# A graph attention layer and a quantised FFN on one core: WO's splits, the layer clears, the softplus and a table load at other places

**Trace summary.** One profiled execution on the slowest core, in us unless ns is written; L12 is line 12 of the kernel. 1 busy time (PEld: TensorE's weight loads), 2 busy tenths in 40 slices (PEclk: granted clock), 3 DMA queues, 4 the chain that ended last, 5 costly groups with the idle time before them and its releaser, 6 DMA issues.

```text
span 373.1 us, 5229 instructions
## 1 busy us (share of the span) xinstructions
PE 333.3 (89%) x1879; PEld 301.0 (81%) x1880; DVE 264.8 (71%) x490; ACT 175.4 (47%) x287; POOL 175.9 (47%) x171
## 2 busy tenths in 40 slices
PE   0689999999999999999998999999944989998961
PEld 0689998889999999999998899999934778885520
DVE  4999799684495869689955677678723434788675
ACT  1872342524443545543355879777834524304300
POOL 4559776676777673003771554534644340001112
PEclk9999999999999999999999999999978899999988
DMA  7885725645627457634336121233310110000004
GB/s 237 264 334 170 241 98 169 197 146 167 227 59 244 124 183 260 228 109 156 124 112 197 44 79 37 83 100 98 99 57 1 57 58 0 2 0 0 2 0 169
DMA packets 19080, 46.01 MB, mean 123 GB/s; under 512 B 4096, under 2 KB 9072, under 8 KB 19056
## 3 DMA queue, kind: packets, MB, share of 16 engines
q1 hardware_dynamic: 13296, 36.33, 30.2%
q10 hardware_dynamic: 3552, 6.95, 5.4%
q0 software_dynamic: 2208, 2.42, 2.3%
HBM read 38.58 MB, written 3.96 MB: 114 GB/s over the span
## 4 chain that ended last, share of the span: by engine, by line
PE 79%; DVE 9%; ACT 3%; POOL 3%; DMA 1%; issue 1%; ACTq 1%; SPq 0%; DVEq 0%
PE psum L458 22%; PE psum L459 22%; PE psum L460 22%; PE psum L597 5%; PE psum L714 2%; POOL w_lo L369 2%; PE psum L562 2%; PE psum L563 2%; DMA rows<-x_rows 1%; DVE pT_lo L1188 1%; DVE ffn_out L1305 1%; POOL probs L423 1%; ACTq L790 1%; DVE probs L1044 1%; DVE rows L1314 1%
## 5 line engine op out<-in xcount | busy, mean ns | idle before, releaser
L458 PE MATMUL psum<-xT_hi,w_hi 128*128 128x384 f32 x192 | 64.9, 338 | 2.6 <-POOL w_lo L369 1.5
L751 ACT ACTIVATE w_hi<-raw 128x1024 fp32r<-128x1024 f32 x56 | 58.7, 1054 | 15.7 <-PE psum L460 15.0
L460 PE MATMUL psum<-xT_hi,w_lo 128*128 128x384 f32 x192 | 64.5, 336 | 0.0
L459 PE MATMUL psum<-xT_lo,w_hi 128*128 128x384 f32 x192 | 64.5, 336 | 0.0
L397 POOL DMA_INDIRECT layer<-staged x48 | 53.6, 1116 | 23.1 <-issue 11.6
L948 DVE TENSOR_TENSOR w_lo<-raw,w_hi 128x1024 fp32r<-128x1024 f32 x38 | 50.5, 1336 | 10.2 <-ACT w_hi L751 9.9
L423 POOL TENSOR_SCALAR probs<-probs,row_inv 128x384 f32<-128x384 f32 x48 | 27.3, 586 | 56.3 <-DVE row_inv L1053 56.3
L369 POOL TENSOR_TENSOR w_lo<-raw,w_hi 128x1024 fp32r<-128x1024 f32 x18 | 46.7, 2603 | 13.0 <-ACT w_hi L751 10.8
L458 PE MATMUL psum<-yT_hi,w_hi 128*128 128x384 f32 x128 | 43.3, 338 | 1.0 <-DVE k_lo L1102 1.0
L460 PE MATMUL psum<-yT_hi,w_lo 128*128 128x384 f32 x128 | 43.0, 336 | 0.0
L459 PE MATMUL psum<-yT_lo,w_hi 128*128 128x384 f32 x128 | 43.0, 336 | 0.0
(11 more groups left out here) (175 smaller groups left out, 708.4 us busy)
## 6 DMA issues: line engine op xcount, KB each, us to landing
raw<-weights SPq DMA_DIRECT2D x56, 512.0 KB, 3.5
ffn_raw<-w_gate_up ACTq DMA_DIRECT2D x6, 512.0 KB, 4.5
layer<-picked ACTq DMA_DIRECT2D x3, 576.0 KB, 8.1
rows<-x_rows SPq DMA_DIRECT2D x6, 256.0 KB, 4.5
k_hi<-k_hi SPq DMA_DIRECT2D x16, 96.0 KB, 3.5
k_lo<-k_lo SPq DMA_DIRECT2D x16, 96.0 KB, 3.5
ffn_raw<-w_down ACTq DMA_DIRECT2D x4, 352.0 KB, 5.2
out_rows<-rows SPq DMA_DIRECT2D x5, 256.0 KB, 2.1
```

The costliest lines, as they stand in the source:

```text
L458: pe.matmul(out_ap, a_hi, b_hi, start=first, stop=False)
L459: pe.matmul(out_ap, a_hi, b_lo, start=False, stop=False)
L460: return pe.matmul(out_ap, a_lo, b_hi, start=False, stop=last)
L751: act.activation(w_hi[:, r, :], raw[r][:], ACT.Copy).then_inc(hi_split, 1)
```

**Starting point.**

| what | value |
|---|---|
| median of 3 runs | 375.54 us (374.42 to 376.29) |
| the profiled execution, its time / its span | 374.87 us / 373.1 us |
| TensorE matmul busy | 333.3 us (89%) |
| ScalarE, VectorE, GpSimd busy | 47%, 71%, 47% |
| mean granted TensorE clock, whole span | 0.978 |
| 268.0 to 279.3 us: TensorE busy, granted clock | 6.52 us, 0.80 |
| 279.3 to 290.5 us: TensorE busy, granted clock | 6.43 us, 0.80 |
| 290.5 to 301.7 us: TensorE busy, granted clock | 9.01 us, 0.94 |

**Reference program.**

```python
edge_index = stack([src, dst])
x = x + gnn(layernorm(x), edge_index, edge_type_5, ...)
x = x + ffn(layernorm(x)[None], ...)[0]

# gnn: N = 384, 1024 features, 16 heads of 64, all float32
q = x @ wq.T + bq;  k = x @ wk.T + bk;  v = x @ wv.T + bv
q2 = (q @ wiq.T + biq).reshape(N, H, D).transpose(1, 0, 2)      # k2, v2 likewise
mask = full((N, N), -inf); mask[src, dst] = softplus(edge_type_weights)[edge_type - 1]
mask[i, i] = where(isneginf(mask[i, i]), softplus(edge_type_weights)[3], mask[i, i])
scores = einsum("hnd,hmd->hnm", q2, k2) / 8 + mask[None]
attn = softmax(scores, axis=-1)
out = einsum("hnm,hmd->hnd", attn, v2).transpose(1, 0, 2).reshape(N, 1024)
return out @ wo.T + bo

# ffn: fake-quantised activations (one scale for all of x) and weights (one per row)
gate, up = xq @ wq_gate.T, xq @ wq_up.T                          # 352 wide
return fake_quant(silu(gate) * up) @ wq_down.T
```

**Patch.** Units 48 to 51 (WO 0 to 3) were split in slots 9, 11, 12 and 13 and are now split in slots 8, 9, 10 and 11; K2's units 4 to 7 stay in slots 1, 3, 5 and 7. The matmuls of K2's chunk 2 wait for chunk 0's low parts alone. The layer clears are issued after V's second projection, the softplus is done after V's fourth and sixth, and a two-column exponential, whose result nothing reads, stands before the first copy of K2.

```diff
--- before.py
+++ after.py
@@ -254,9 +254,9 @@
 
         def split_in_slot(s):
 
-            if s % 2 and s < 12:
-                return unit(K2, 4) + s // 2
-            return {12: unit(WO, 2), 13: unit(WO, 3)}.get(s)
+            if s < 8:
+                return unit(K2, 4) + s // 2 if s % 2 else None
+            return unit(WO, s - 8) if s < 8 + RING else None
 
         def k2_bank(c):
 
@@ -516,7 +516,7 @@
                     if c == 0:
                         pe.wait_ge(ffn_ready, 10)
                     elif c > 1:
-                        pe.wait_ge(k2_ready, 2 * c)
+                        pe.wait_ge(k2_ready, 2 * c if c > 2 else 2)
                 for k in range(half * KT // 2, (half + 1) * KT // 2):
                     if c == 0:
                         pe.wait_ge(y_ready, Y_BEFORE[K] + k + 1)
@@ -785,19 +785,6 @@
                                      w_down[4 * t + 2 * g:4 * t + 2 * g + 2].rearrange("t p i -> p t i")) \
                             .then_inc(ffn_landed, 16)
 
-            act.wait_ge(blank_ready, NT + 1)
-            for g in range(LAYERS):
-                act.dma_start(layers[g][0:N * N, :].rearrange("(m p n) o -> p m (n o)", p=P, n=N),
-                              (picked[0] if g else mask)[:].bitcast(I32)).then_inc(layers_cleared, 16)
-
-            act.wait_ge(consts_landed, 48)
-            act.activation(clip[:, 1, :], clip[:, 0, :], ACT.Exp, scale=-1.0).then_inc(softplus_exp, 1)
-            act.activation(type_w[:, 1, :], type_w[:, 0, :], ACT.Abs).then_inc(act_step, 1)
-            act.wait_ge(act_step, 1)
-            act.activation(type_w[:, 2, :], type_w[:, 1, :], ACT.Exp, scale=-1.0).then_inc(act_step, 1)
-            act.wait_ge(act_step, 2)
-            act.activation(type_w[:, 3, :], type_w[:, 2, :], ACT.Ln, bias=1.0).then_inc(softplus_exp, 1)
-
             def project_unit(p, i):
                 u, r = unit(p, i), i % RING
                 high_part(u + AHEAD)
@@ -838,9 +825,24 @@
                                    scale=-1.0, accum_out=row_sum[:, b, m:m + 1]).then_inc(exp_ready, 1)
 
             for i in range(KT):
+                if i == 0:
+                    act.wait_ge(consts_landed, 48)
                 project_unit(V, i)
+                if i == 1:
+                    act.wait_ge(blank_ready, NT + 1)
+                    for g in range(LAYERS):
+                        act.dma_start(layers[g][0:N * N, :].rearrange("(m p n) o -> p m (n o)", p=P, n=N),
+                                      (picked[0] if g else mask)[:].bitcast(I32)).then_inc(layers_cleared, 16)
+                if i == 3:
+                    act.activation(clip[:, 1, :], clip[:, 0, :], ACT.Exp, scale=-1.0).then_inc(softplus_exp, 1)
+                    act.activation(type_w[:, 1, :], type_w[:, 0, :], ACT.Abs).then_inc(act_step, 1)
+                    act.wait_ge(act_step, 1)
+                    act.activation(type_w[:, 2, :], type_w[:, 1, :], ACT.Exp, scale=-1.0).then_inc(act_step, 1)
                 if i == 4:
                     load_ffn(0)
+                if i == 5:
+                    act.wait_ge(act_step, 2)
+                    act.activation(type_w[:, 3, :], type_w[:, 2, :], ACT.Ln, bias=1.0).then_inc(softplus_exp, 1)
             for i in range(KT):
                 h = i // RING
                 high_part(unit(V2, i) + AHEAD)
@@ -873,6 +875,7 @@
 
             for u in range(unit(K2, 2), unit(K2, 4)):
                 high_part(u)
+            act.activation(top[:, 16:18], clip[:, 0, :], ACT.Exp, scale=-1.0)
             k2_head(0)
             k2_head(1)
             act.wait_ge(mask_ready, 1)
```

**Estimate beforehand.** For heads 11 to 13 it took a serial chain, not TensorE's work or any one engine, as the bound. Terms 12.5 + 1 - 0.7 + 1.2 + 0.8 = 14.8 us off 375.5 gave 360.8 us, range 357.8 to 365.5.

**Effect.** Change in run time: -4.2%.

The kernel after took 358.86 us (median of 4 runs, 358.61 to 358.96), the kernel before beside it 375.04 us: a ratio of 0.9575, with a 95% interval of 0.9549 to 0.9601. The medians are 16.2 us apart, and the ratio says 4.2% faster.

A forecast was written before the change was run, and what follows sets the result against it.

The forecast's parts named there:

- GpSimd's normalising: Heads 11 to 13: GpSimd splits a WO unit only after normalising head s+2, making a serial chain with TensorE.
- The two long slots: Transposes of heads 11 to 12 and 12 to 13, 11.3 and 11.2 us, fall to 5.0 each: 12.5 us gained.
- Heads 13 to 15: This 11.1 us stretch loses one ScalarE copy of a unit and part of the low clock: 1 us gained.
- The crowded slots 8 and 10: Slots now holding a key chunk's copy and a unit's copy on ScalarE: about 0.7 us lost.
- The start: Clears and softplus stood ahead of unit 2's ScalarE copy, TensorE waiting 1.5 us; moving them gives back about 1.2 us.
- moved behind projections that have slack: At the start, the step by which the four clearing stores and the softplus give back about 1.2 us.
- Chunk 2's wait and the early table: Narrower wait of chunk 2 removes up to the 1.0 us on k_lo; with the early table, 0.8 us gained.
- The strongest way to the other side: Clears starve V's projections and slots 8 to 11 stretch over 1.5 us each: 378 us; slower overall had chance 0.02.

**Why the prediction was right, and where its terms were off.**

**The main cause.** The kernel got faster because TensorE no longer waits for WO's units in slots 12 and 13. They were split behind the normalising of head s+2, that is behind TensorE's own latest scores. With the new slots of the splits alone, the kernel went from 374.05 to 359.62 us: 14.4 us, where the whole change gave 16.2. That the order is the cause, not the load of the slots, is shown by the kernel in which the splits stay in slots 11 to 13 but stand ahead of exponentials and normalising: 361.29 us, 12.8 us off. There ScalarE's and GpSimd's part of the split moved together; what either gives alone was not tried. The forecast named GpSimd's normalising only, and ScalarE's copy stood behind the same head's exponentials.

**The two long slots.** I forecast that 11.3 and 11.2 us would fall to 5.0 each, 12.5 us; they fell to 5.02 and 4.31, 13.2 us. Ahead of head 13's transposes stands one output block, not two, and the stretch is 0.7 us shorter for it; I had taken the two-block stretch for both. Of the 13.2 us, 9.6 are the waits themselves. The remaining 3.6 I put down to the clock, by the rows and not by a run of its own: it was 0.80 in both stretches before and is 1.00 after, and the transposes of head 12 took 1.92 us before and 0.98 after. Behind the first wait the granted clock was 0.50, which is 1.2 GHz, from 276.4 to 279.3 us, and 1.00 again from 282.0 to 284.4 us.

**Heads 13 to 15.** Forecast 1 us, measured 1.28 (11.13 to 9.85 us). 0.62 of it are head 13's transposes, 1.73 us before and 1.11 after; how much the missing copy on ScalarE gave was not tried.

**The crowded slots 8 and 10.** Forecast 0.7 us lost; measured nothing. Between the transposes of heads 8 and 9, 9 and 10, and 10 and 11 lie 5.70, 5.68 and 5.01 us after (they start at 250.26, 255.96, 261.64 and 266.65); in the kernel before it was 5.70, 5.69 and 5.01. From 249.10 to 266.65 us ScalarE was busy 15.92 of 17.55 us, and TensorE all of them. ScalarE's extra copy fitted in its idle time.

**The start.** Forecast 1.2 us back from moving the clears and the softplus, and the step that failed is "moved behind projections that have slack". The clears held ScalarE's queue for 4.1 us behind V's second projection, unit 4's copy came late, and TensorE waited 0.8 us for it (0.4 us in another execution). Behind that, V2's first unit waited 0.7 us for VectorE, whose edge preparation, searches for doubles and low part ran without a break up to it. That list had grown longer by the move itself: the edge preparation, done at 21.53 us before, was done at 26.09 us after, as GpSimd's low parts now ran beside it. So TensorE's wait of 1.5 us for unit 2 became two, of 0.8 and 0.7, and from V's first to V2's first matmul it was 35.40 us before and 35.41 after. With clears and softplus put back the kernel took 358.96 us and the kernel after beside it 358.00. That is 0.96 us by the medians, with intervals that overlap; the traces of the two show 0.55 us before V2.

That ScalarE's queue alone did not hold the gain was shown by issuing the clears one at a time: the wait for unit 4 went, and the kernel took 363.31 us. VectorE's small operations ran beside GpSimd's low parts and took 2.3 us for 0.2, and two of the searches' comparisons took 2.75 and 2.47 us for 1.2. With the clears still spread and the edge preparation behind two searches, the kernel took 358.11 us.

**Chunk 2's wait and the early table.** Forecast 0.8 us together; the traces show about 1.3: from V2's first matmul to head 1's transposes 158.80 us before (52.74 to 211.54), 157.52 after (52.67 to 210.19), and 158.79 with the new slots alone. The wait of 1.0 us for k_lo and the table load of 1.28 us ahead of the first exponential both went from that place; which of the two gave how much was not tried apart. The rows suggest that each was needed. TensorE reached head 1's scores 1.31 us earlier (202.25 for 203.56) before any exponential mattered. But GpSimd's normalising, ahead of head 0's transposes, began at 205.65 us before and at 204.35 after, with the first exponential at 203.05 and 201.70.

**The sum.** In the two traces the terms add up to 13.2 + 1.3 + 0 + 0 + 1.3 = 15.8 us, where the forecast had 12.5 + 1 - 0.7 + 1.2 + 0.8 = 14.8. It came as near as that partly by luck: four terms were forecast too low (the loss of 0.7 us that did not come is one), and the start, forecast too high, took back about half of what they were short.

**The strongest way to the other side.** The forecast named the clears as a danger to V's projections, through ScalarE and the weights' transfers. They were one, but for 0.8 us; the starving that cost several us came with the clears spread, and through VectorE, not through the weights' transfers.

**What to carry to other kernels.**

When an engine's list has a long-lead job (a weight's split) and a job that answers to the latest work of the bottleneck engine, put the long-lead job ahead, or a slot earlier: in its old place it made a serial chain in which no engine but TensorE was over half busy (GpSimd 5.6 of 11.3 us), and TensorE waited 4.8 us in each of two slots. Before a job is moved "to where there is slack", look at what the freed engine will start earlier and beside which operations that will then run. A short wait of the bottleneck costs more than itself when its clock falls behind it, so price both from the trace.

**What the runs showed of the hardware.**

A VectorE operation on 128 x 48 elements took 2.28 to 2.46 us beside a low part on GpSimd and 0.17 to 0.25 us without one; it ended when GpSimd's instruction did. The comparison of the keys (two operands in SBUF, the on-chip memory) took 1.2 us alone, and up to 2.76 us, in one kernel 3.19, beside GpSimd. The reduction behind it took 1.21 us in all eight instances of every trace, whatever ran beside it. The Trainium skill, "SBUF — State Buffer", section "Who interferes with whom", says that a VectorE operation in a mode that uses both of its port pairs and a GpSimd operation exclude each other for a whole instruction, whichever came first, that so do one with two operands in SBUF and a GpSimd operation that reads SBUF, and that a reduction isn't held up. The traces agree: 2.28 us for 0.2, 2.75 for 1.2, and 1.21 throughout.

Issuing one clear of 576 KB took ScalarE's queue 0.4 us when it stood alone or was the first of four, and 1.4 us on average in the three behind the first (kernel after).

Two waits of TensorE, of 2.2 and 1.8 us with only two small matmuls between them, were followed by a granted clock of 0.50 from 55 to 60 us, where TensorE had started again at 55.90. In the kernel after, two shorter waits, of 0.8 and 0.7 us and 18 us apart, left it at 1.00.
